# Row sums of the softmax written into spare columns of the scores' PSUM banks, with a new order of work

### What is the reference?

```python
def block(x):
    x = x + layernorm(attn(layernorm(x), Wqkv, Wo))
    return x + layernorm(ffn(layernorm(x), w, w1, w2, bias))

def attn(x, Wqkv, Wo):
    q, k, v = split(x @ Wqkv.T)            # per head
    q, k = q + pe, k + pe
    scores = where(causal, q @ k.T / 8, -inf)
    return (softmax(scores) @ v) @ Wo.T

def ffn(x, w, w1, w2, bias):
    return tanh(x @ w @ w1 @ w2 + bias)
```

### What does the change do?

The row sums' tile in SBUF is gone. The exponential's accumulator output goes to column 384 + t of the PSUM bank that holds the scores of its head (t is the tile of queries), and the reciprocal reads the four sums of a unit from there. With it, the tables of engines and banks, the lists of all four engines and TensorE's extra waits are new; the steps themselves and the number of matmuls are the same. Where TensorE waited for the exponentials of a unit before it used the scores' banks again, it now waits for the reciprocal of its sums. The diff, with the middle parts of the lists left out:

```diff
--- before.py
+++ after.py
@@ -23,41 +23,41 @@
 
 SCALED_BY = (
     "pool", "pool", "pool", "pool", "pool", "pool", "pool", "pool",
-    "pool", "dve", "act", "pool", "pool", "pool", "pool", "dve",
+    "pool", "pool", "pool", "pool", "pool", "pool", "dve", "act",
 )
 TURNED_BY = (
-    "act", "act", "act", "act", "dve", "dve", "act", "act",
-    "act", "dve", "act", "act", "act", "act", "act", "act",
+    "act", "act", "act", "act", "act", "dve", "act", "act",
+    "dve", "act", "act", "act", "act", "act", "act", "act",
 )
 HEADS_BY = (
-    "act", "act", "dve", "dve", "dve", "dve", "act", "act",
-    "act", "act", "dve", "dve", "act", "dve", "act", "dve",
+    "dve", "act", "dve", "dve", "dve", "dve", "dve", "dve",
+    "dve", "act", "dve", "dve", "act", "dve", "act", "dve",
     "dve",
 )
 VALS_BY = ("act", "act", "act", "act", "act", "act", "dve", "act")
 W_LO_BY = ("dve", "pool", "pool", "pool")
-X_HI_BY = ("act", "dve", "act", "dve")
+X_HI_BY = ("act", "act", "act", "act")
 XN_BY = ("none", "pool", "pool", "pool")
 FUSED_BY = ("act", "dve")
-Y_BY = ("dve", "act", "act", "act", "act")
-FFN_NORM_BY = ("dve", "dve", "dve")
-OUT_BY = ("pool", "pool", "pool")
+Y_BY = ("act", "act", "act", "act", "act")
+FFN_NORM_BY = ("dve", "pool", "dve")
+OUT_BY = ("dve", "dve", "pool")
 EPS_BY = {
-    "x": ("dve", "pool", "pool", "dve"),
-    "attn": ("pool", "pool", "dve", "dve", "dve"),
-    "y": ("dve", "pool", "dve", "pool", "dve"),
-    "ffn": ("dve", "dve", "pool", "dve", "dve"),
+    "x": ("dve", "dve", "dve", "dve"),
+    "attn": ("dve", "pool", "dve", "dve", "dve"),
+    "y": ("dve", "dve", "pool", "pool", "pool"),
+    "ffn": ("dve", "pool", "pool", "dve", "dve"),
 }
-QK_BANK = (1, 7, 4, 3, 5, 7, 6, 3, 7, 6, 0, 1, 7, 6, 3, 6)
-SCORES_BANK = (2, 0, 4, 0, 4, 0, 4, 2, 2, 0, 4, 0, 2, 0, 2, 0)
-TURNED_BANK = (2, 2, 0, 0, 4, 4, 2, 2, 4, 0, 4, 4, 4, 2, 2, 0)
-HEADS_BANK = (6, 7, 6, 2, 3, 6, 2, 6, 6, 0, 4, 6, 4, 7, 2, 0)
-VALS_BANK = (6, 7, 6, 2, 4, 7, 7, 4)
-X_BANK = (7, 2, 7, 7)
-FUSED_BANK = (6, 6)
-ATTN_BANK = (7, 7, 5, 1, 0)
-Y_BANK = (5, 6, 7, 1, 5)
-FFN_BANK = (4, 7, 2, 0, 2)
+QK_BANK = (7, 1, 4, 7, 6, 7, 4, 6, 6, 4, 6, 6, 2, 3, 6, 6)
+SCORES_BANK = (2, 0, 2, 2, 4, 0, 2, 4, 0, 0, 2, 4, 4, 0, 2, 4)
+TURNED_BANK = (4, 0, 0, 2, 4, 2, 4, 0, 2, 0, 2, 0, 0, 2, 4, 0)
+HEADS_BANK = (7, 7, 4, 7, 6, 7, 1, 6, 6, 2, 1, 3, 7, 2, 3, 0)
+VALS_BANK = (5, 4, 4, 0, 7, 5, 7, 5)
+X_BANK = (3, 6, 6, 7)
+FUSED_BANK = (7, 5)
+ATTN_BANK = (6, 7, 6, 4, 7)
+Y_BANK = (2, 6, 1, 3, 5)
+FFN_BANK = (2, 1, 1, 6, 1)
 
 
 def share(by, i):
@@ -136,7 +136,7 @@
         ffn, ffn_th, ffn_n, x2 = (each(n, [P, TT, E]) for n in ("ffn", "ffn_th", "ffn_n", "x2"))
 
         qk = each("qk", [P, 2, T], n=UNITS)
-        neg_max, row_sum, inv_sum = (sb(n, [P, UNITS, 2 * TT]) for n in ("neg_max", "row_sum", "inv_sum"))
+        neg_max, inv_sum = (sb(n, [P, UNITS, 2 * TT]) for n in ("neg_max", "inv_sum"))
 
         probs = each("probs", [P, 2, SC], n=PROBS_SLOTS)
         pt0, pt1 = each("pt0", [P, 2, T], n=TURNED_SLOTS), each("pt1", [P, 2, P], n=TURNED_SLOTS)
@@ -187,6 +187,10 @@
 
         def scores_place(u, h):
             return banks[:, SCORES_BANK[u] + h, :]
+
+        def sums_place(u):
+
+            return banks[:, SCORES_BANK[u]:SCORES_BANK[u] + 2, SC:SC + TT]
 
         def turned_place(u, f):
             return banks[:, TURNED_BANK[u] + f, :]
@@ -320,7 +324,7 @@
                     for h in range(2):
                         i = 2 * t + h
                         ins = nc.scalar.activation(some[:, h, lo:hi], scores_place(u, h)[:, lo:hi], ACT.Exp,
-                                                   bias=neg_max[:, u, i:i + 1], scale=-1.0, accum_out=row_sum[:, u, i:i + 1])
+                                                   bias=neg_max[:, u, i:i + 1], scale=-1.0, accum_out=sums_place(u)[:, h, t:t + 1])
                 ins.then_inc(exps_done, 1)
 
             def scale_probs(u):
@@ -370,63 +374,63 @@
                 else:
                     nc.scalar.activation(ffn_th[b][:, t, :], ffn[b][:, t, :], ACT.Tanh).then_inc(tanh_done, 1)
 
+            round_w(0)
             norm_x_first()
-            round_w(0)
             keep_x_hi(0)
             round_w(1)
             round_w(2)
             round_w(3)
             exps(0)
-            exps(1)
-            exps(2)
+            keep_x_hi(1)
             keep_vals(0, 0)
             keep_vals(0, 1)
+            exps(1)
+            keep_vals(1, 0)
+            exps(2)
+            keep_vals(1, 1)
+            keep_x_hi(2)
             keep_turned(0)
+            keep_turned(1)
             exps(3)
-            keep_vals(1, 0)
-            keep_turned(1)
-            keep_x_hi(2)
             exps(4)
             exps(5)
-            keep_vals(1, 1)
+            keep_vals(2, 0)
+            keep_vals(2, 1)
+            exps(6)
             keep_turned(2)
-            exps(6)
+            keep_x_hi(3)
+            keep_turned(3)
             exps(7)
-            keep_heads(0)
...
@@ -512,47 +516,45 @@
             make_rstd("x", 0)
             take_w_rest(1)
             take_w_rest(2)
-            add_eps("x", 1)
             make_rstd("x", 1)
             take_w_rest(3)
             norm_x(1)
             scale_probs(0)
-            scale_probs(1)
-            add_eps("x", 2)
             make_rstd("x", 2)
             norm_x(2)
-            center_first()
+            scale_probs(1)
             make_rstd("x", 3)
             scale_probs(2)
-            norm_x(3)
             scale_probs(3)
             scale_probs(4)
+            norm_x(3)
+            center_first()
             scale_probs(5)
             scale_probs(6)
             scale_probs(7)
-            center_wo()
             scale_probs(8)
-            add_eps("attn", 0)
+            scale_probs(9)
+            scale_probs(10)
+            scale_probs(11)
             make_rstd("attn", 0)
-            scale_probs(11)
+            scale_probs(12)
+            add_eps("attn", 1)
+            make_rstd("attn", 1)
             make_rstd("y", 0)
-            add_eps("attn", 1)
-            scale_probs(12)
-            make_rstd("attn", 1)
+            make_rstd("y", 1)
             scale_probs(13)
-            scale_probs(14)
-            add_eps("y", 1)
-            make_rstd("y", 1)
+            make_rstd("ffn", 0)
+            add_eps("ffn", 1)
             make_rstd("attn", 2)
-            make_rstd("ffn", 0)
-            make_out(0)
+            make_rstd("ffn", 1)
+            norm_ffn(1)
+            add_eps("y", 2)
             make_rstd("y", 2)
-            make_rstd("ffn", 1)
             make_rstd("attn", LAST, 0)
             make_rstd("attn", LAST, 1)
             add_eps("y", LAST, 0)
             make_rstd("y", LAST, 0)
-            make_out(1)
+            add_eps("y", LAST, 1)
             make_rstd("y", LAST, 1)
             add_eps("ffn", 2)
             make_rstd("ffn", 2)
@@ -677,7 +679,7 @@
 
             def invert_sums(u):
                 dve.wait_ge(exps_done, u + 1)
-                nc.vector.reciprocal(inv_sum[:, u, :], row_sum[:, u, :]).then_inc(inv_found, 1)
+                nc.vector.reciprocal(inv_sum[:, u, :].rearrange("p (t h) -> p h t", h=2), sums_place(u)).then_inc(inv_found, 1)
 
             def scale_probs(u):
                 dve.wait_ge(inv_found, u + 1)
@@ -770,108 +772,111 @@
             keep_x_lo(0)
             keep_qk(0)
             stats_x(1)
+            take_moments("x", 1)
+            add_eps("x", 1)
             keep_qk(1)
-            take_moments("x", 1)
             row_max(0)
             keep_qk(2)
             row_max(1)
             invert_sums(0)
+            stats_x(2)
+            sum_first()
+            keep_x_lo(1)
+            take_moments("x", 2)
+            mean_first()
+            add_eps("x", 2)
+            keep_qk(3)
             row_max(2)
-            keep_qk(3)
-            keep_x_hi(1)
             invert_sums(1)
-            keep_x_lo(1)
-            stats_x(2)
+            keep_qk(4)
+            keep_qk(5)
             stats_x(3)
+            invert_sums(2)
+            keep_qk(6)
+            take_moments("x", 3)
+            keep_x_lo(2)
+            add_eps("x", 3)
             row_max(3)
...
             stats_ffn(0)
-            add_eps("attn", 2)
             take_moments("ffn", 0)
             add_eps("ffn", 0)
-            add_bias(1)
+            stats_ffn(1)
+            take_moments("ffn", 1)
+            add_eps("attn", 2)
+            norm_ffn(0)
+            make_out(0)
             make_x1(2)
-            norm_ffn(0)
             stats_y(2)
             keep_heads(13)
+            make_out(1)
+            keep_last_heads(0)
+            keep_last_heads(1)
             take_moments("y", 2)
-            stats_ffn(1)
-            add_eps("y", 2)
-            keep_last_heads(0)
-            take_moments("ffn", 1)
-            keep_last_heads(1)
-            add_eps("ffn", 1)
             add_eps("attn", LAST, 0)
-            norm_ffn(1)
```

(306 more changed lines are left out.)

38 lines of the change are left out of this document (removed).

### What does the profiler show before the change?

How to read it: one execution, slowest core, us unless ns; L and a number is a source line. 1 busy time by engine, 2 the same in 40 slices (tenths; PEclk the granted TensorE clock), 3 DMA queues, 4 the chain that set the end, 5 groups by cost and what they waited for, 6 DMA issues and landing times.

```text
span 76.7 us, 2120 instructions; the slowest of 8 cores (75.7 to 76.7 us)
## 1 busy us (share of the span) xinstructions
PE 67.0 (87%) x693; PEld 56.1 (73%) x693; DVE 61.9 (81%) x282; ACT 53.7 (70%) x208; POOL 45.2 (59%) x74
## 2 busy tenths in 40 slices
PE   4994897999999999999999999999999999975000
PEld 3752776878999979988787997998789967953000
DVE  0063699999999999997967959998888899489980
ACT  3305426999999699697947899799979978235100
POOL 3012859965837999840695009338915673759860
PEclk9999999999999999999999999999999999999655
DMA  0778970000000000000000000000000000200213
GB/s 7 204 144 238 287 201 12 0 4 9 4 0 0 0 9 0 0 0 0 4 9 0 0 0 0 13 0 0 0 13 0 0 0 0 68 0 0 77 34 103
DMA packets 4027, 2.76 MB, mean 36 GB/s; under 512 B 304, under 2 KB 3760, under 8 KB 4016
## 3 DMA queue, kind: packets, MB, share of 16 engines
q1 hardware_dynamic: 3728, 2.49, 11.8%
q10 hardware_dynamic: 288, 0.13, 0.6%
HBM read 2.10 MB, written 0.52 MB: 34 GB/s over the span
## 4 chain that ended last, share of the span: by engine, by line
PE 73%; DVE 13%; DMA 5%; POOL 2%; issue 2%; ACT 1%; DVEq 0%; POOLq 0%
PE banks L951 15%; PE banks L974 15%; PE banks L962 8%; PE banks L988 7%; PE banks L929 5%; DMA x_in<-in_x 5%; PE banks L930 4%; PE banks L934 4%; PE banks L942 3%; PE banks L996 3%; PE banks L944 2%; PE banks L943 2%; PE banks L918 2%; DVE qk L662 2%; DVE ffn L734 2%
## 5 line engine op out<-in xcount | busy, mean ns | idle before, releaser
L322 ACT ACTIVATE probs<-banks,neg_max 128x256 f32<-128x256 f32 (+1 forms) x64 | 26.2, 437 | 2.9 <-DVE neg_max L674 2.7
L509 POOL TENSOR_TENSOR probs<-probs,inv_sum 128x512 f32<-128x512 f32 (+1 forms) x26 | 20.9, 828 | 6.9 <-DVE inv_sum L680 6.9
L674 DVE CUSTOM_DVE_ANT_0 banks<-banks,mask 128x256 f32<-128x256 f32 (+1 forms) x64 | 20.8, 390 | 1.3 <-PE banks L951 1.0
L951 PE MATMUL banks<-qk 64*128 64x256 f32 (+1 forms) x128 | 14.4, 345 | 0.4 <-DVE qk L662 0.4
L340 ACT COPY pt<-banks 128x512 f32<-128x512 f32 (+1 forms) x26 | 11.3, 503 | 4.2 <-PE banks L962 4.2
L322 ACT ACTIVATION_READ_ACCUMULATOR probs<-banks,neg_max 128x1 f32 x64 | 14.1, 221 | 0.0
L951 PEld LDWEIGHTS banks<-qk 64*128 64x128 f32 x128 | 11.0, 186 | 3.0 <-DVE qk L662 0.6
L974 PE MATMUL banks<-pt,vals 128*64 128x256 f32 (+1 forms) x128 | 11.7, 331 | 0.0
L662 DVE TENSOR_TENSOR qk<-banks,pe 128x512 f32<-128x512 f32 x16 | 10.8, 682 | 1.1 <-PE banks L934 1.0
L974 PEld LDWEIGHTS banks<-pt,vals 128*64 128x64 f32 x128 | 8.0, 137 | 2.8
L929 PE MATMUL banks<-xt_hi,w_hi 128*128 128x256 f32 x32 | 8.9, 302 | 0.4 <-POOL w_lo L453 0.2
(11 more groups left out here) (88 smaller groups left out, 119.1 us busy)
## 6 DMA issues: line engine op xcount, KB each, us to landing
x_in<-in_x SPq DMA_DIRECT2D x4, 128.0 KB, 5.0
w_raw<-in_w_qkv_t SPq DMA_DIRECT2D x2, 256.0 KB, 5.0
out_x<-x SPq DMA_DIRECT2D x3, 128.0 KB, 2.0
w_raw<-in_w_qkv_t SPq DMA_DIRECT2D x2, 128.0 KB, 3.9
wo<-in_w_o_t SPq DMA_DIRECT2D x1, 256.0 KB, 5.9
w_ffn_sb<-in_w_ffn SPq DMA_DIRECT2D x1, 192.0 KB, 5.4
pe<-pe_table SPq DMA_DIRECT2D x1, 128.0 KB, 3.9
ident<-identity ACTq DMA_DIRECT2D x1, 64.0 KB, 2.1
```

Source lines behind the costliest of these rows:

```text
L322: ins = nc.scalar.activation(some[:, h, lo:hi], scores_place(u, h)[:, lo:hi], ACT.Exp, bias=neg_max[:, u, i:i + 1], scale=-1.0, accum_out= ...
L509: ins = nc.gpsimd.tensor_tensor(some, some, inv, ALU.mult)
L674: ins = nc.vector.tensor_tensor_reduce(some, some, mask[:, t * P:2 * P], -SCALE, HIGHEST, ALU.add, ALU.min, neg_max[:, u, i:i + 1])
L951: ins = mm(scores_place(u, h)[:, at:at + keys], qk[u][r, 0, q_lo:q_lo + P], qk[u][r, 1, 0:keys], start=(at == 0), stop=True, skip_group_ch ...
```

### How fast was the old version?

| what | value |
|---|---|
| time, median of 3 runs | 79.29 us (79.16 to 79.35) |
| time of the profiled execution | 78.49 us |
| its span (slowest core) | 76.7 us |
| TensorE busy | 67.0 us (87%) |
| VectorE busy | 61.9 us (81%) |
| ScalarE busy | 53.7 us (70%) |
| GpSimd busy | 45.2 us (59%) |
| share of TensorE in the chain that ended last | 73% |
| granted TensorE clock, mean of the two dies | 0.978 and 0.969 |

### What happened to the run time?

New time over old: 1.0193, so slower.

The changed kernel takes 80.58 us (median of 5 runs, 80.32 to 81.58), the kernel before 79.16 us (78.40 to 79.35). The ratio is 1.0193, with a 95% interval of 1.0147 to 1.0239: slower by 1.5 to 2.4%, and above the forecast range. One core was disturbed in the profiled run of the changed kernel (79.0 us, the others 76.9 to 77.9 us), so its lines are taken from core 6 (77.3 us, clock 0.983), and those of before from core 6 too (76.7 us).

The account below looks back on a forecast made before the run. The prediction took TensorE to bound the kernel where the change acts, so the new order at the two ends decides: 79.3 - 0.4 (head) - 0.15 (tail), about 78.8 us, with a range of 77.9 to 80.0 us.

Parts of the forecast that it names:

- TensorE bounds the body, so a faster ScalarE gives nothing there: Between 20 and 50 us: TensorE is busy 10.00 of every 10 us, so ScalarE's 3.2 us gain lies nearly all under it.
- The assumed 50 ns per accumulator read: ScalarE's 64 accumulator reads, 221 ns each: a read into PSUM was assumed some 50 ns shorter, 3.2 us in all.
- A bank that is free only after its reciprocal costs 0.2 us, mostly covered: Scores banks in PSUM: free only after the reciprocal, some 0.2 us later, mostly covered by the other banks.
- At the head 0.4 us is gained: Ahead of the third unit's scores: two other products fill TensorE's wait for the third q and k, about 0.4 us gained.
- At the tail 0.1 to 0.2 us is gained: norm_ffn(1) and make_out(1) change engines and move ahead of the last attention product: 0.1 to 0.2 us gained.
- In between, the regrouping on TensorE gives or takes 0.3 us: Between head and tail: regrouping small transposes and scores on TensorE may give or take 0.3 us.
- The strongest way to the slower side: a late link starves TensorE, 80.1 us: Second unit's later exponentials and gating reciprocals starve TensorE once or twice, 0.92 us each; slower by over 0.3%: chance 0.26.

### Why was the prediction wrong?

**The main cause of the 1.4 us is the new order, on TensorE.** With the new order and the row sums back in SBUF, the kernel took 80.62 us, as long as the changed kernel (80.58 us). TensorE's body, from the first q and k to the start of the attention product of the last sequence, grew from 57.86 to 59.13 us, and what lies after it stayed at 11.1 us. The largest part of that growth is the number of changes between weight shapes in TensorE's list, 33 against 29. Six more of them, put into the kernel before, made the same 32 matmuls take 4.30 in place of 3.26 us, so 0.17 us each. The lengths of the steps in both traces give the same price, and four changes make 0.7 us. That share is worked out from the price and the count; no run gave it back in the time. The next part is a wait of 0.42 us late in the body, for a reciprocal on which a bank of scores now hangs; with the sums in SBUF and the same order, TensorE waited 0.31 us there for slower exponentials, so the order leaves no slack at this step with either place of the sums. A gain of 0.56 us at the head stands against them. The first q and k took 0.2 us longer, which differs as much between traces of kernels with the same head. Some 0.5 us is spread over steps by less than 0.15 us each, and its cause stays open.

The Trainium skill, page "TensorEngine Tiling (Array Packing)", section Key Properties, says that a change of the tiling mode, and not of the tile alone, drains TensorE. Where the weights' shape changes here, the traces agree: the load of the new shape started with its own matmul, 0.20 us after its forerunner, where loads of an unchanged shape of 128 x 128 ran under the matmul ahead and starts were 0.11 us apart.

Point by point:

- *TensorE bounds the body, so a faster ScalarE gives nothing there.* Right. The assumed 50 ns per accumulator read was about right too, some 44 ns (from the first to the fourth exponential of a unit 1.13 us against 1.26 us): the read is hardly shorter (225 ns, against 221 before and 234 in the same order with the sums in SBUF), but the next exponential starts sooner. The Trainium skill, page "ScalarE: Activation LUTs", section "Step-by-step: what each stage is for", says that an ACTIVATE has a lower latency to PSUM than to SBUF. Here the exponential itself still goes to SBUF and only its sum goes to PSUM; the starts of the exponentials, 0.42 against 0.47 us apart, agree with it for the sum. It left no gain in the time that could be measured.
- *A bank that is free only after its reciprocal costs 0.2 us, mostly covered.* Wrong in size, and the reason matters. The 0.17 us of the reciprocal is not the cost; its place in VectorE's list is. With the sums in PSUM and the old order nearly untouched, the kernel took 92.65 us: one reciprocal started 2.5 us after its sums were there, behind a row maximum and a copy. The new order pulls the reciprocals forward. What was left of this cost in the changed kernel was one wait of 0.42 us; with the sums back in SBUF the same step waited 0.31 us for the exponentials.
- *At the head 0.4 us is gained.* Right: the wait ahead of the third unit's scores went, 0.56 us in the median of the cores.
- *At the tail 0.1 to 0.2 us is gained.* Wrong: 11.1 us before and after. The normalization and the sum that moved were not on the chain that ended last; behind the attention product it went over the sums of squares, x1, the statistics, the bias and the last tiles' own normalization, which take as long as before.
- *In between, the regrouping on TensorE gives or takes 0.3 us.* **This is the step that failed.** It was put at zero in the sum, but it has a price that the trace of before could have given: 29 changes of shape at 0.17 us make 5 us of TensorE's body, and the new number can be counted in TensorE's list. Outside the head's gain of 0.56 us the body lost 1.8 us: 0.7 us by the changes of shape, 0.42 us by the late wait, 0.2 us at the first q and k, which differ as much from trace to trace, and 0.5 us whose cause stays open.
- *The strongest way to the slower side: a late link starves TensorE, 80.1 us.* A late link was indeed a part, in unit 13 and not in the second unit, but it explains 0.42 us only, and 80.1 us was too low since the changes of shape were not in it. The range ended at 80.0 us for the same reason. (Beside the two value copies it is the rounding of the second sequence's x, and no rounding of q and k, that now stands ahead of the second unit's exponentials.)

What stays open: whether the order could be mended. Bringing the changed kernel back to 29 changes gave 81.37 us, against 80.84 us for the changed kernel beside it, with a new wait of 0.58 us for ScalarE's copies. Moving two pairs of steps to take the 0.42 us away gave 80.70 us, with a new wait of about 1 us.

### What carries over to other kernels?

On a full TensorE, don't stop at busy time: count how often the list goes from one weight shape to another, take the price of one such change from the starts in the trace (here 0.17 us), and multiply. When a buffer's release moves from one engine's step to another's, its cost is not the length of that step but how late it stands in that engine's list; look there before anything else. And in a kernel whose lists run in order, a step that is moved away from where it cost something may have been filling a wait.

### What did the runs show of the hardware?

- With the accumulator output in PSUM the next exponential starts 50 ns after the start of the read, in place of 92 ns with the output in SBUF, in either order of work. The read's mean is 225 ns against 234 in the new order and 217 against 221 in the old one.
- In the kernel with long waits (sums in PSUM, old order) the granted clock of TensorE fell in the middle of the work on some cores and not on others. Core 7, whose span was 90.4 us (stretch, then busy us of each engine, the granted clock):

```profile
30.00:34.00 4.00, 2.33 (x22) 1.88 (x18) 4.00 (x14) 3.30 (x17) 3.54 (x5) 1.00 0.00 0
34.00:38.00 4.00, 2.83 (x15) 2.25 (x17) 1.02 (x4) 0.59 (x1) 2.68 (x4) 0.72 0.00 0
38.00:42.00 4.00, 4.00 (x37) 3.59 (x34) 2.29 (x10) 2.26 (x10) 1.54 (x2) 0.50 0.01 2
```

TensorE had been busy for 2.33 of 4 us, the clock then fell from the upper level (1.00, 2.4 GHz) to the lower (0.50, 1.2 GHz), and at 38 us it worked through at the lower one. On core 6 of the same run TensorE was busy for 3.24, 2.41, 3.96 and 1.98 us in the four stretches from 30 to 46 us, the clock stayed at 1.00 and the span was 86.7 us. So of the 13.5 us that this kernel lost, some 4 us may be the clock's (90.4 against 86.7 us, an estimate), and the rest are the waits'.
